# Four places for the rows of the rotation of q and k

**Profile.** How to read it: one execution, slowest core, us unless ns; L and a number is a source line. 1 busy time by engine, 2 the same in 40 slices (tenths; PEclk the granted TensorE clock), 3 DMA queues, 4 the chain that set the end, 5 groups by cost and what they waited for, 6 DMA issues and landing times.

```text
span 1964.4 us, 31878 instructions; the slowest of 8 cores (1940.9 to 1964.4 us)
## 1 busy us (share of the span) xinstructions
PE 1585.0 (81%) x9795; PEld 750.3 (38%) x9795; DVE 1525.7 (78%) x1358; ACT 1137.7 (58%) x1524; POOL 1095.0 (56%) x549
## 2 busy tenths in 40 slices
PE   4587687677787718778888788887799999989999
PEld 4344344344444413333322222222134444464444
DVE  6799999999999956788798899998748888861101
ACT  6588888877788744455378788998613333320000
POOL 0199999989999903334555566566515555550000
PEclk9689989989888858899969889899779999999999
DMA  6811011611112175775333333367572233257453
GB/s 162 201 38 34 22 34 34 108 54 55 33 33 66 33 214 149 193 202 159 98 112 110 100 114 113 107 151 155 130 137 64 69 81 81 60 115 187 135 133 90
DMA packets 235448, 204.64 MB, mean 104 GB/s; under 512 B 142033, under 2 KB 188594, under 8 KB 234738
## 3 DMA queue, kind: packets, MB, share of 16 engines
q1 hardware_dynamic: 230482, 193.74, 38.1%
q0 software_dynamic: 4032, 8.72, 2.8%
q10 hardware_dynamic: 768, 0.14, 0.0%
HBM read 111.60 MB, written 58.26 MB: 86 GB/s over the span
## 4 chain that ended last, share of the span: by engine, by line
PE 40%; DVE 19%; issue 15%; DVEq 8%; ACT 7%; DMA 6%; SPq 3%; POOL 1%; ACTq 1%; POOLq 0%
PE ps L1714 14%; DVE h_s L994 12%; PE ps L1826 8%; DVEq L1049 3%; PE ps L1817 3%; PE ps L1489 3%; PE ps L1510 2%; PE ps L1292 2%; DVEq L1077 2%; ACT dA_s L861 2%; PE ps L1513 2%; ACT prob L1581 2%; DMA swp<-raw 1%; PE ps L1532 1%; DMA q_v<-x_scr 1%
## 5 line engine op out<-in xcount | busy, mean ns | idle before, releaser
L1014 POOL TENSOR_TENSOR hc_s<-h_s,C_b 128x1024 bf16<-128x1024 f32 x256 | 549.8, 2149 | 126.9 <-DVE h_s L994 107.8
L1581 ACT ACTIVATE prob<-ps,shf_p 128x1024 bf16<-128x1024 f32 (+1 forms) x320 | 303.4, 996 | 52.1 <-PE ps L1493 33.5
L1061 POOL TENSOR_TENSOR q_v<-q_v,q_rs 128x1024 f32<-128x1024 f32 (+1 forms) x84 | 195.4, 2326 | 242.8 <-DVE q_rs L1053 242.8
L1099 POOL TENSOR_TENSOR q_w<-q_r,q_am 128x1024 bf16<-128x1024 f32 (+1 forms) x132 | 247.4, 1874 | 135.5 <-DVE q_r L1080 131.1
L861 ACT ACTIVATE dA_s<-delta_b,w_acol 128x1024 bf16<-128x1024 bf16 x256 | 289.7, 1138 | 53.7 <-DVE h_s L994 53.3
L994 DVE TENSOR_TENSOR_SCAN h_s<-dA_s,carry,ps 128x1024 f32<-128x1024 bf16 x128 | 289.1, 2322 | 7.8 <-PE ps L712 6.3
L994 DVE TENSOR_TENSOR_SCAN h_s<-dA_s,ps 128x1024 f32<-128x1024 bf16 x128 | 280.8, 2265 | 16.1 <-PE ps L712 13.0
L712 PE MATMUL ps<-diag,uT_s 128*128 128x128 bf16 x2048 | 171.9, 232 | 140.9 <-DVE h_s L994 139.7
L712 PEld LDWEIGHTS ps<-diag,uT_s 128*128 128x128 bf16 x2048 | 136.9, 104 | 245.7 <-issue 236.5
L1489 PE MATMUL ps<-qT,kT 64*128 64x512 bf16 (+3 forms) x640 | 126.6, 388 | 84.0 <-ACT prob L1581 75.9
L1733 ACT ACTIVATE g_s<-ps 128x512 f32<-128x512 f32 (+1 forms) x96 | 53.8, 560 | 217.5 <-PE ps L1714 129.0
(11 more groups left out here) (167 smaller groups left out, 2516.8 us busy)
## 6 DMA issues: line engine op xcount, KB each, us to landing
q_v<-w_gate SPq DMA_DIRECT2D x22, 512.0 KB, 4.0
q_v<-w_up SPq DMA_DIRECT2D x22, 512.0 KB, 4.0
hq_scr<-q_w SPq DMA_DIRECT2D x40, 256.0 KB, 2.1
xa<-x SPq DMA_DIRECT2D x16, 512.0 KB, 10.6
C_b<-c_scr SPq DMA_DIRECT2D x32, 256.0 KB, 10.5
xp_s<-x SPq DMA_DIRECT2D x16, 512.0 KB, 5.2
x_scr<-xp_s SPq DMA_DIRECT2D x16, 512.0 KB, 3.2
q_v<-x_scr SPq DMA_DIRECT2D x16, 512.0 KB, 4.5
```

The source lines that it names most:

```text
L1014: pool.tensor_tensor(slot(P.t["hc_s"], s % 5, HF), slot(P.t["h_s"], s % 3, HF), slot(P.t["C_b"], n, HF), Alu.mult).then_inc(P.sem("sc_hc"), 1)
L1061: pool.tensor_tensor(blocks(slot(P.t["q_v"], k % 3, 1024)[:, 0:w], w), blocks(src, w), rs, Alu.mult).then_inc(P.sem("q_v"), 1)
L1099: pool.tensor_tensor(blocks(slot(P.t["q_w"], k % 3, 1024)[:, 0:w], w), blocks(slot(P.t["q_r"], k % 2, 1024)[:, 0:w], w), am, Alu.mult).the ...
L1581: act.activation(both_heads(slot(P.t["prob"], V % 4, 1024), lo), both_heads(P.bank(2 * (V % 2), 2), lo), Act.Exp, bias=P.t["shf_p"][:, g:g ...
```

**Timings so far.**

| | before |
|---|---|
| median of 3 runs | 1964.33 us |
| the profiled execution, its time | 1966.26 us |
| the profiled execution, span of the slowest core (6) | 1964.4 us |
| spans of the 8 cores | 1940.9 to 1964.4 us |
| busy: PE, DVE, ACT, POOL | 1585.0, 1525.7, 1137.7, 1095.0 us |
| mean granted TensorE clock, core 6 | 0.905 |
| first and last matmul issue of q and k | 737.3 and 910.5 us |

**Task.**

```python
def _rotate(x, cos, sin):
    x1 = x[..., 0::2]; x2 = x[..., 1::2]
    return jnp.stack([x1 * cos - x2 * sin, x1 * sin + x2 * cos], axis=-1).reshape(x.shape)

qkv = (x @ w_qkv).reshape(b, n, 3, N_HEADS, D_HEAD)      # x: layer norm, n = 2048, 16 heads of 64
q, k, v = (qkv[:, :, 0], qkv[:, :, 1], qkv[:, :, 2])     # then transposed to (b, head, n, d)
theta = pos[None, None, :, None] * INV_FREQ[None, None, None, :] * scale[None, :, None, None]
cos, sin = (jnp.cos(theta), jnp.sin(theta))
q = _rotate(q, cos, sin); k = _rotate(k, cos, sin)
scores = jnp.einsum('bhqd,bhkd->bhqk', q, k) / math.sqrt(D_HEAD)
```

**Change tried.**

`raw` and `swp` get four places, the tables two for each half (they are loaded a whole pair of heads at a time, hf 0 and 1 together, after the swap of every fourth unit), with semaphores to match. Squares come five units after their matmuls instead of three, the norms six instead of four. `sin_t` and `raw` now lie where the upper half of `v_s` is written, so the fifth v copy waits for the last rotation.

```diff
--- before.py
+++ after.py
@@ -119,6 +119,8 @@
 K = 1024
 
 
+NR = 4
+
 SBUF_MAP = [
     ("c_identf", 128, 128, F32, 0), ("c_identb", 128, 128, BF16, 512), ("c_mneg", 128, 256, BF16, 768),
     ("w_xpb", 128, 768, BF16, 1280), ("w_dtt", 64, 1024, BF16, 2816), ("bias_b", 1, 1024, BF16, 4864),
@@ -161,8 +163,8 @@
     ("qT", 128, 8 * T, BF16, 12 * K), ("kT", 128, 8 * T, BF16, 76 * K), ("v_s", 128, 16 * 1024, BF16, 108 * K),
 
     ("wqk", 128, 4 * 1024, BF16, 141 * K), ("wv0", 128, 4096, BF16, 149 * K), ("wv1", 128, 4096, BF16, 191 * K),
-    ("cos_t", 128, 2 * HF, BF16, 157 * K), ("sin_t", 128, 2 * HF, BF16, 161 * K), ("raw", 128, 2 * HF, BF16, 165 * K),
-    ("swp", 128, 2 * HF, BF16, 169 * K), ("sq_s", 128, 2 * HF, BF16, 1280), ("nm", 128, 128, F32, 5376),
+    ("cos_t", 128, 4 * HF, BF16, 157 * K), ("sin_t", 128, 4 * HF, BF16, 124 * K), ("raw", 128, NR * HF, BF16, 132 * K),
+    ("swp", 128, NR * HF, BF16, 165 * K), ("sq_s", 128, 2 * HF, BF16, 1280), ("nm", 128, 128, F32, 5376),
 
     ("avT", 128, 8 * T, BF16, 44 * K), ("prob", 128, 4 * 1024, BF16, 141 * K), ("av_s", 128, 8 * 512, F32, 149 * K),
     ("rcp_s", 128, 512, F32, 165 * K), ("c_pick", 128, 512, F32, 167 * K), ("c_comb", 128, 72, BF16, 169 * K),
@@ -1301,8 +1303,8 @@
             qk_unit(P, pe, m)
         else:
             v_unit(P, pe, m - 32)
-        if 4 <= m < 36:
-            qk_norms(P, pe, m - 4)
+        if 6 <= m < 38:
+            qk_norms(P, pe, m - 6)
         if m == 41:
             pe.wait_ge(P.sem("bound_in"), 1)
             for qk in range(2):
@@ -1330,16 +1332,18 @@
     for m in range(48):
         if m < 32:
             act.wait_ge(P.sem("qk_mm"), m + 1)
-            if m >= 2:
-                act.wait_ge(P.sem("rot_done"), m - 1)
-            act.copy(slot(t["raw"], m % 2, HF), P.bank(2 * (m % 2), 2)).then_inc(P.sem("qk_evicted"), 1)
+            if m >= NR:
+                act.wait_ge(P.sem("rot_done"), m - NR + 1)
+            act.copy(slot(t["raw"], m % NR, HF), P.bank(2 * (m % 2), 2)).then_inc(P.sem("qk_evicted"), 1)
         else:
             vh, kp = (m - 32) // 8, m % 8
             act.wait_ge(P.sem("v_mm"), m - 31)
+            if kp == 4 and vh == 0:
+                act.wait_ge(P.sem("rot_done"), 32)
             act.copy(t["v_s"][:].rearrange("p (k h m) -> p k h m", k=16, h=16)[:, 2 * kp:2 * kp + 2, 8 * vh:8 * vh + 8, :],
                      P.bank(2 * (m % 2), 2).rearrange("p (k h m) -> p k h m", k=2, h=8)).then_inc(P.sem("v_evicted"), 1)
-        if 3 <= m < 35:
-            qk_square(P, act, m - 3)
+        if 5 <= m < 37:
+            qk_square(P, act, m - 5)
         for p in qkv_steps(m):
             step_scalar(P, act, p)
         if m == 43:
@@ -1353,12 +1357,12 @@
 def qk_rotate(P, dve, m):
     t = P.t
     dc, qk, hf = m // 4, m // 2 % 2, m % 2
-    raw, sw = slot(t["raw"], m % 2, HF), slot(t["swp"], m % 2, HF)
+    raw, sw = slot(t["raw"], m % NR, HF), slot(t["swp"], m % NR, HF)
     dve.wait_ge(P.sem("qk_evicted"), m + 1)
-    dve.wait_ge(P.sem(f"rot_tab{hf}"), 32 * (m // 4 + 1))
-    dve.wait_ge(P.sem(f"rot_swapped{m % 2}"), 64 * (m // 2 + 1))
-    dve.tensor_tensor(raw, raw, slot(t["cos_t"], hf, HF), Alu.mult)
-    dve.tensor_tensor(sw, sw, slot(t["sin_t"], hf, HF), Alu.mult)
+    dve.wait_ge(P.sem(f"rot_tab{dc % 2}{hf}"), 32 * (dc // 2 + 1))
+    dve.wait_ge(P.sem(f"rot_swapped{m % NR}"), 64 * (m // NR + 1))
+    dve.tensor_tensor(raw, raw, table_slot(P, "cos_t", dc, hf), Alu.mult)
+    dve.tensor_tensor(sw, sw, table_slot(P, "sin_t", dc, hf), Alu.mult)
     dve.drain()
     dve.tensor_tensor(t["kT" if qk else "qT"][:, dc * T + hf * HF:dc * T + (hf + 1) * HF], raw, sw,
                       Alu.add).then_inc(P.sem("rot_done"), 1)
@@ -1419,13 +1423,17 @@
     dve.tensor_scalar(t["dneg"][:], t["c_identb"][0:64, 0:64], mh[:, 5:6], None, Alu.mult).then_inc(P.sem("bound_diag"), 1)
 
 
-def table_load(P, sp, m):
-
-    dc, hf = m // 4, m % 2
-    for tile, scr in (("cos_t", "cos_scr"), ("sin_t", "sin_scr")):
-        sp.dma_start(out=slot(P.t[tile], hf, HF),
-                     in_=P.d[scr][2 * dc:2 * dc + 2].rearrange("h b i t -> (h b i) t")[:, hf * HF:(hf + 1) * HF]
-                     ).then_inc(P.sem(f"rot_tab{hf}"), 16)
+def table_slot(P, name, dc, hf):
+    return slot(P.t[name], 2 * (dc % 2) + hf, HF)
+
+
+def table_load(P, sp, dc):
+
+    for hf in range(2):
+        for tile, scr in (("cos_t", "cos_scr"), ("sin_t", "sin_scr")):
+            sp.dma_start(out=table_slot(P, tile, dc, hf),
+                         in_=P.d[scr][2 * dc:2 * dc + 2].rearrange("h b i t -> (h b i) t")[:, hf * HF:(hf + 1) * HF]
+                         ).then_inc(P.sem(f"rot_tab{dc % 2}{hf}"), 16)
 
 
 def qkv_sync(P, sp):
@@ -1433,18 +1441,18 @@
     for m in range(48):
         for p in qkv_steps(m):
             step_sync(P, sp, p)
+        if m < 2:
+            table_load(P, sp, m)
         if m < 32:
-            s = m % 2
-            if m // 2 % 2 == 0:
-                if m >= 4:
-                    sp.wait_ge(P.sem("rot_done"), m - 1)
-                table_load(P, sp, m)
+            s = m % NR
             sp.wait_ge(P.sem("qk_evicted"), m + 1)
-            if m >= 2:
-                sp.wait_ge(P.sem("rot_done"), m - 1)
+            if m >= NR:
+                sp.wait_ge(P.sem("rot_done"), m - NR + 1)
             for g in range(4):
                 sp.dma_start(out=slot(t["swp"], s, HF)[32 * g:32 * g + 32, :],
                              in_=slot(t["raw"], s, HF)[32 * (g ^ 1):32 * (g ^ 1) + 32, :]).then_inc(P.sem(f"rot_swapped{s}"), 16)
+            if m % 4 == 3 and 7 <= m < 31:
+                table_load(P, sp, m // 4 + 1)
```

**Predicted.** The prediction took q and k to be bound by a loop of two-place waits: copy for rotation, rotation for swapped rows. About 19 us there plus 3 us beside v made 22 us, giving 1942 us, range 1925 to 1962.

**Outcome.** The kernel now needs 0.85% more time.

The kernel after the change takes 1981.19 us (median of 9 runs) against 1965.94 us before (9 runs on the same chips). The ratio is 1.0085, with a 95% interval of 1.0064 to 1.0107: slower by about 17 us, where 22 us less were forecast. Some executions, up to half of a kernel's, ran with one die at a lower clock and took some 60 to 115 us more; ratios leave them out, medians don't always.

What follows compares the result with a forecast made beforehand.

Steps and rivals of the forecast that it cites:

- four places remove that wait nearly whole: In q and k, ScalarE's copy of unit m waits for the rotation of unit m-2, 66.3 us; four places remove nearly all.
- No work is removed: In q and k, copies, swaps, tables, rotations, norms and the quantizer's steps between them all stay.
- so the part becomes limited by VectorE: With the waits shortened, q and k was to be limited by VectorE's 134.6 us busy time plus short gaps.
- The 22 us: Whole gain forecast: about 19 us in q and k plus 3 us beside v, carried through to the stage's closing fence.
- the 19 us of q and k: Gain in q and k: up to 27 us of the wait for swapped rows can go, some 8 us of it stays.
- The 3 us more: TensorE may enter the v units with two more rotations outstanding, which VectorE does beside v: 3 us counted.
- Some 8 us of the wait for swapped rows stay: In q and k, of up to 27 us of the rotation's wait for swapped rows that can go, some 8 us stays.
- the same bytes come in less time: Reason some 8 us stays: DMA engines already have a share of 0.61 to 0.74 in q and k.
- 7.9 + 8: Wait for swapped rows expected to stay in q and k: longest wait, 7.9 us at the start, plus some 8 us.
- The way to the slower side: Denser TensorE loses clock while swaps and tables queue; eats 22 us and 5 more, 1969 us; slower by over 1%: 0.05.
- loses its clock: TensorE in q and k, denser than before, gets a lower granted clock; it was 0.84 in one of four windows.
- The other half of that way: Swaps and tables queue up in the DMA engines, and the gaps come back as waits for matmuls and rows.

**Why the prediction was wrong.**

The forecast was 1942 us, with 1925 to 1962 as range; measured was 1981.19 us, a ratio of 1.0085 (1.0064 to 1.0107).

**The main cause of the outcome is the order of issue in SyncE's program.** The change loads the tables of a pair of heads in one burst, four loads of 256 KB, directly ahead of the quantizer's x load. In the changed kernel two units took 14.8 us where that burst is between a copy and the next x load, and 9.5 us right after, where it is not: 2.1 us of the difference are its issuing, the rest mostly a landing of the x load in 8.0 instead of 4.7 us. The six pairs of units with the burst took 15.0 us each on average and seven without it 10.0 us, where two units took 11.4 us before: 22 us lost and 10 won back. The rest of the 20.3 us by which q and k grew lies at the two ends, 5 us in the first pairs, which load the tables of two pairs of heads, and 3 us in the last. With this burst and only two places for the rows the kernel took 1.0098 of the time before; with four places and the tables loaded as before, 1.0000; with four places and the burst issued behind the x load, 1.0011. So the loss follows the burst's position, and not the number of places. The burst does its harm through ScalarE's wait at the x load: with the burst left ahead of the load and ScalarE's normalizing of x moved one unit later, the kernel took 0.9942 of the time before.

**ScalarE's copy waits for the rotation, and four places remove that wait nearly whole: right, but it brought no time.** It was 66.3 us and is gone from the view.

**"No work is removed", and "so the part becomes limited by VectorE": this step failed.** It counted the table loads and the quantizer's steps as the same work as before, and put the wait of ScalarE at the x load, and the new place of the table loads ahead of that load, at nothing. ScalarE works through its program in order, and normalizing the next x tile stands in it between copies. Before, ScalarE came there late, held up by the rotation, and the load had mostly landed (15.2 us of waits). Now it comes at once and stands 88.5 us; VectorE was busy 124.2 of the 177 us from 737 to 914 us, less than the 134.6 before. The load, in turn, is issued by SyncE behind the swaps of those same copies, which closes a loop: copy, swap, x load, normalizing, next copy. Even without the burst in its way this loop gave nothing over the old one: with four places and the old table loads ScalarE waited 62.6 us for the load, and the time was unchanged. The Trainium skill, PSUM — Partial Sum Buffer, section Engine vs sequencer instructions, says that the queues of ScalarE, VectorE and GpSimd are strictly first in, first out; the trace agrees: ScalarE stood idle for 8.6 us at the load, until 871.6 us, while a unit to be copied lay finished in PSUM from about 864 us on.

**The 22 us, had this loop not been there: the 19 us of q and k near, the whole twice too large.** With ScalarE's normalizing moved one unit later in the changed kernel and nothing else, its wait for the load fell to 28.0 us, q and k took 155.2 us against 173.2 before (18 us less; forecast were 19), VectorE was busy 86% of the stretch, and the chain of work that ended last ran through it for more than three quarters (770 to 890 us): there VectorE was the limit. The 3 us more that were to come from rotations done beside the v units did not: to the first softmax operation the stage was 13 us shorter, so 5 us were given back beside v. (In the changed kernel itself the part from the last q and k matmul to the first softmax operation was 3.6 us shorter than before; whether for the forecast reason is not shown.) The kernel took 0.9942 of the time before, about 11 us less, half of the 22.

**Some 8 us of the wait for swapped rows stay, since "the same bytes come in less time": near without the loop, and no account of the loss.** In the changed kernel this wait rose from 34.8 to 52.3 us, while the share of the DMA engines fell, from 0.73 and 0.71 to 0.60 and 0.62 in the two stretches from 820 to 914 us. With only ScalarE's normalizing moved and no DMA changed it fell to 16.9 us (forecast were 7.9 + 8), at 191 GB/s and a share of 0.69. Behind a burst the DMA engines are well filled for some us (a share of 0.88 from 862 to 866 us and 0.83 to 872 us); it is the order of issue that puts this time in front of ScalarE. The Trainium skill, DMA: Bandwidth & Descriptors, section Issuing engines are not separate DMA queues, says that DMAs issued by ScalarE, SyncE or GpSimd run on the same 16 engines and interleave, and that several issuers save only time on the sequencer. No run here shows what another issuer would do, as none moved the tables to one.

**The way to the slower side, a denser TensorE that "loses its clock": the opposite.** In the changed kernel TensorE waited six times from 790 to 924 us for 6.3 to 8.1 us at a stretch, and the unit after each such wait took 4.9 to 6.4 us instead of 3.6. In one of these gaps, in which it ran nothing from 867.5 to 874.8 us, the granted clock was 0.50 from 872 to 876 us, the lower of its two levels (1.2 of 2.4 GHz). Over 737 to 914 us it was 0.85, against 0.91 before. In the kernel with the normalizing one unit later, where TensorE was busy longer (143.8 us of that stretch, against 124.0 in the changed kernel), it was 0.93. How much of the loss the slower units make up was not separated. The other half of that way, gaps that come back as waits for rows, did come (52.3 us), through the x load and the late copies, not through DMA engines that were full throughout.

**What to carry to other kernels.**

When a wait is taken away by more places, follow the freed engine down its own program to the next wait, and follow that wait's DMA up the issuing engine's program: what stands ahead of it there becomes part of the loop. A wait that looks small in the profile before (15.2 us here) may be small only because the engine comes late. Move a wait to where its engine has other work behind it done (the later normalizing: 0.9942), rather than an issue ahead of work that others need (the earlier load: 1.0209), and don't put a burst of loads that aren't due ahead of one at which an engine stands waiting with other work behind it. The last holds only there: with ScalarE's normalizing one unit later, the burst ahead of the x load gave 0.9942, and behind it 0.9986.

**What the runs showed of the hardware.**

- TensorE's granted clock was lower in the kernels with gaps and higher in the denser one. Over 737 to 914 us, by core: 0.78 to 0.86 with the x load one unit earlier, 0.82 to 0.88 with two places and the tables' burst, 0.84 to 0.88 in the changed kernel, 0.89 to 0.93 before, 0.93 to 0.98 with the normalizing one unit later. These are the stretches of the profiled core, in this order, the fastest left out:

```profile
737.00:914.00 177.00, 122.99 (x590) 52.37 (x603) 112.70 (x132) 74.41 (x75) 54.06 (x36) 0.80 0.57 154
737.00:914.00 177.00, 130.91 (x640) 54.68 (x638) 117.97 (x146) 77.48 (x78) 58.19 (x39) 0.82 0.63 164
737.00:914.00 177.00, 124.01 (x674) 54.66 (x673) 124.21 (x151) 80.58 (x82) 61.27 (x40) 0.85 0.65 170
737.00:914.00 177.00, 133.91 (x737) 58.31 (x738) 134.60 (x165) 88.94 (x90) 64.82 (x42) 0.91 0.69 183
```

And the stretch of the changed kernel at the end of a gap of TensorE:

```profile
872.00:876.00 4.00, 1.20 (x11) 0.67 (x12) 1.99 (x3) 4.00 (x5) 1.31 (x2) 0.50 0.49 73
```

- In the changed kernel a 512 KB load landed in 4.7 us with only the swap of 256 KB issued just ahead of it, and in 8.0 us with 1 MB of tables between, 13 us apart. The six loads right behind such a burst landed in 7.0 to 8.8 us, the seven others issued from 765 to 901 us in 4.0 to 7.0 us.
